# One order for h and its two split parts: group of 4 batches, time, batch

### What is the reference?

```python
h = relu(einsum('ts,bsh->bth', adj, x @ Wg0 + bg0))
h = relu(einsum('ts,bsh->bth', adj, h @ Wg1 + bg1))
for p in range(1, 5):                       # window length
    nw = T // p
    wins = h[:, :nw * p, :].reshape(B * nw, p, H)
    last = lstm_last(Wih[p-1], Whh[p-1], bih[p-1], bhh[p-1], wins)   # zero state, p steps
    h = h.at[:, arange(nw) * p + (p - 1), :].set(last.reshape(B, nw, H))
x = layernorm(x + h)
...
agg = einsum('nm,bmd->bnd', A_hat, x)
h = relu(batchnorm(agg.reshape(-1, d) @ W1.T + b1, g1, be1))
x = layernorm(x + batchnorm(h @ W2.T + b2, g2, be2))
```

### What was edited?

hT, h_hi and h_lo get the shape [group, time, batch in the group]. The two readers of the second graph product (ScalarE for g_hi, VectorE for g_lo) read it with a step of 128 columns, so that g_hi, g_lo, the gates and h of p = 1 have the columns of a group in the order time, batch. The window tiles have the order group, window, batch, in runs of four batches. The transposes take the data of one batch with a step of four elements, and the copy of h for them is one run per partition.

```diff
-        hT = at("hT", 0, [P, B, T])
-        h_hi = at("h_hi", 32, [P, T, B], F32R)
-        h_lo = at("h_lo", 64, [P, T, B], F32R)
+        hT = at("hT", 0, [P, G, T, GB])
+        h_hi = at("h_hi", 32, [P, G, T, GB], F32R)
+        h_lo = at("h_lo", 64, [P, G, T, GB], F32R)
...
         def windows(buf, p, it, s, j):
 
-            return buf[:, bass.ds(tile_start(p, it, s), p * WIN[p]), :].rearrange(
-                "p (w j) b -> p w j b", j=p)[:, :, j, :]
-
-        def windows_bt(buf, p, it, s, j):
-
-            return buf[:, :, bass.ds(tile_start(p, it, s), p * WIN[p])].rearrange(
-                "p b (w j) -> p w j b", j=p)[:, :, j, :]
+            return buf[:, :, bass.ds(tile_start(p, it, s), p * WIN[p]), :].rearrange(
+                "p g (w j) b -> p g w j b", j=p)[:, :, :, j, :]
 
         def tb(ap, p):
-            return ap[:, 0:WIN[p] * B].rearrange("p (w b) -> p w b", b=B)
+            return ap[:, 0:WIN[p] * B].rearrange("p (g w b) -> p g w b", g=G, b=GB)
+
+        def batch_of(ap, k):
+
+            return ap.rearrange("p (t b) -> p t b", b=GB)[:, :, k]
...
-                sp.dma_start(hstage[:, q, :].rearrange("p (b t) -> p b t", b=GB),
-                             hT[:, batches(it, q), :]).then_inc(res_in[q], 16)
+                sp.dma_start(hstage[:, q, :], hT[:, bass.ds(it * Q + q, 1), :, :].rearrange(
+                    "p g t b -> p (g t b)")).then_inc(res_in[q], 16)
...
-                    for part, data in enumerate((x_res[:, q * GB + k, :], hT[:, q * GB + k, :]) if first else
-                                                (res[:, q, cols], hstage[:, q, cols])):
+                    for part, data in enumerate((x_res[:, q * GB + k, :], hT[:, q, :, k]) if first else
+                                                (res[:, q, cols], batch_of(hstage[:, q, :], k))):
                         last = nc.tensor.matmul(bank[q][:, cols], data, ident[:, :], start=part == 0,
                                                 stop=part == 1, is_transpose=True)
...
-                    nc.scalar.activation(g_hi[:, q, :], bank[q][:, :], ACT.Relu).then_inc(g_hi_ready, 1)
+                    nc.scalar.activation(g_hi[:, q, :].rearrange("p (t b) -> p t b", b=GB),
+                                         bank[q][:, :].rearrange("p (b t) -> p t b", b=GB),
+                                         ACT.Relu).then_inc(g_hi_ready, 1)
...
-            def one_parts_at(buf, it, q):
-                return buf[:, :, batches(it, q)].rearrange("p t b -> p b t")
+            def one_at(buf, it, q):
+                return buf[:, bass.ds(it * Q + q, 1), :, :].rearrange("p g t b -> p (g t b)")
 
             def one_full(it, q):
-                o_gate, tanh_c = (x[:, q % 2, :].rearrange("p (b t) -> p b t", b=GB) for x in (go, gg))
                 dve.wait_ge(one.tanh_ready, it * Q + (q + 1))
-                V.tensor_tensor(hT[:, batches(it, q), :], o_gate, tanh_c, ALU.mult).then_inc(one.h_full, 1)
+                V.tensor_tensor(one_at(hT, it, q), go[:, q % 2, :], gg[:, q % 2, :], ALU.mult).then_inc(one.h_full, 1)
 
             def one_hi(it, q):
                 dve.wait_ge(one.h_full, it * Q + (q + 1))
-                V.tensor_copy(one_parts_at(h_hi, it, q), hT[:, batches(it, q), :]).then_inc(one.h_hi, 1)
+                V.tensor_copy(one_at(h_hi, it, q), one_at(hT, it, q)).then_inc(one.h_hi, 1)
 
             def one_lo(it, q):
                 dve.wait_ge(one.h_hi, it * Q + (q + 1))
-                V.tensor_tensor(one_parts_at(h_lo, it, q), hT[:, batches(it, q), :],
-                                one_parts_at(h_hi, it, q).bitcast(F32), ALU.subtract
-                                ).then_inc(one.h_ready.sem, 1)
+                V.tensor_tensor(one_at(h_lo, it, q), one_at(hT, it, q), one_at(h_hi, it, q).bitcast(F32),
+                                ALU.subtract).then_inc(one.h_ready.sem, 1)
 
             def relu_lo(it, q):
                 dve.wait_ge(g_hi_ready, it * Q + (q + 1))
-                V.scalar_tensor_tensor(out=g_lo[:, q, :], in0=bank[q][:, :], scalar=0.0,
-                                       in1=g_hi[:, q, :].bitcast(F32), op0=ALU.max,
+                by_time = lambda x: x.rearrange("p (t b) -> p t b", b=GB)
+                V.scalar_tensor_tensor(out=by_time(g_lo[:, q, :]),
+                                       in0=bank[q][:, :].rearrange("p (b t) -> p t b", b=GB), scalar=0.0,
+                                       in1=by_time(g_hi[:, q, :]).bitcast(F32), op0=ALU.max,
                                        op1=ALU.subtract).then_inc(g_lo_ready, 1)
...
             def h_places(p, it, j, s):
                 if j == p - 1:
-                    return windows_bt(hT, p, it, s, j), windows(h_hi, p, it, s, j), windows(h_lo, p, it, s, j)
+                    return tuple(windows(x, p, it, s, j) for x in (hT, h_hi, h_lo))
                 return tuple(tb(x[:, s, :], p) for x in (hbuf, hs_hi, hs_lo))
```

### Where does the old version spend its time?

The page is one execution under the profiler, slowest core; times in us unless marked ns, Lnnn a source line. Parts: engine busy times, 40 slices in busy tenths (PEclk is TensorE's granted clock), DMA queues, the critical chain, the costliest instruction groups (busy, mean ns, idle before and its releaser), DMA issues.

```text
span 470.4 us, 7063 instructions
## 1 busy us (share of the span) xinstructions
PE 440.3 (94%) x2298; PEld 352.2 (75%) x2298; DVE 354.7 (75%) x713; ACT 300.2 (64%) x530; POOL 14.0 (3%) x20
## 2 busy tenths in 40 slices
PE   8988999976999999999999999999989999999991
PEld 8977988956777877888888888887877665544761
DVE  4598787877388879887888876775657876688786
ACT  2545656563466666666666666665368888792895
POOL 0920000000000000000000000000000000000000
PEclk9999999999799999999999999999999999999997
DMA  8220200008000000000000000000445611000044
GB/s 315 78 91 1 89 0 0 0 0 341 17 1 0 0 0 0 2 0 2 0 0 0 1 0 1 1 0 2 177 171 189 245 68 45 0 1 1 23 157 179
DMA packets 11112, 25.89 MB, mean 55 GB/s; under 512 B 1360, under 2 KB 1360, under 8 KB 10832
## 3 DMA queue, kind: packets, MB, share of 16 engines
q1 hardware_dynamic: 10944, 25.32, 14.4%
q10 hardware_dynamic: 144, 0.26, 0.2%
HBM read 10.90 MB, written 4.19 MB: 32 GB/s over the span
## 4 chain that ended last, share of the span: by engine, by line
PE 62%; DVE 18%; ACT 11%; issue 7%; DMA 1%; DVEq 1%; ACTq 0%
PE bank L342 14%; PE bank L346 14%; PE bank L343 13%; PE bank L537 6%; PE bank L493 4%; PE bank L351 3%; PE bank L465 3%; PE bank L479 3%; ACT x L741 2%; DVE h_hi L822 2%; DVE cell L809 2%; DVE h_lo L826 2%; DVE hT L818 2%; DVE lnst L1056 1%; ACT gg L596 1%
## 5 line engine op out<-in xcount | busy, mean ns | idle before, releaser
L342 PE MATMUL bank<-h_hi,lw_lo 128*128 (+2 forms) x182 | 71.3, 392 | 5.2 <-DVE h_lo L826 3.6
L343 PE MATMUL bank<-h_hi,lw_hi 128*128 (+2 forms) x182 | 70.6, 388 | 0.0
L346 PE MATMUL bank<-h_lo,lw_hi 128*128 (+2 forms) x182 | 70.4, 387 | 0.0
L638 ACT ACTIVATE gg<-cell 128x512 f32<-128x512 f32 (+1 forms) x50 | 30.7, 613 | 57.0 <-DVE cell L890 34.1
L342 PE MATMUL bank<-hs_hi,lw_lo 128*128 128x512 f32 (+1 forms) x128 | 49.3, 385 | 1.7 <-DVE hs_hi L912 1.7
L580 ACT ACTIVATE gi<-bank,lbias 128x512 f32<-128x512 f32 (+1 forms) x66 | 44.1, 668 | 10.4 <-PE bank L346 10.4
L346 PE MATMUL bank<-hs_lo,lw_hi 128*128 128x512 f32 (+1 forms) x128 | 49.9, 390 | 0.0
L343 PE MATMUL bank<-hs_hi,lw_hi 128*128 128x512 f32 (+1 forms) x128 | 48.8, 381 | 0.0
L580 ACT ACTIVATE go<-bank,lbias 128x512 f32<-128x512 f32 (+1 forms) x66 | 44.7, 677 | 0.6 <-PE bank L346 0.6
L342 PEld LDWEIGHTS bank<-h_hi,lw_lo 128*128 128x128 f32 x182 | 34.7, 191 | 13.8 <-DVE h_lo L826 3.8
L580 ACT ACTIVATE gg<-bank,lbias 128x512 f32<-128x512 f32 (+1 forms) x66 | 44.4, 672 | 0.4 <-PE bank L346 0.4
(11 more groups left out here) (113 smaller groups left out, 840.0 us busy)
## 6 DMA issues: line engine op xcount, KB each, us to landing
x_res<-xT_dram SPq DMA_DIRECT2D x1, 4096.0 KB, 12.8
x<-x1s SPq DMA_DIRECT2D x16, 256.0 KB, 2.5
out_dram<-x SPq DMA_DIRECT2D x16, 256.0 KB, 2.0
xt_in<-xT_dram SPq DMA_DIRECT2D x15, 256.0 KB, 3.0
res<-x_res SPq DMA_DIRECT2D x12, 256.0 KB, 2.4
hstage<-hT SPq DMA_DIRECT2D x12, 256.0 KB, 2.5
lw_raw<-lw_dram SPq DMA_DIRECT2D x1, 1792.0 KB, 8.5
mats<-mats_dram SPq DMA_DIRECT2D x1, 384.0 KB, 5.0
```

Of the source, the lines that this page charges most:

```text
L342: nc.tensor.matmul(out, lw_lo[:, wk, cols], hi, start=start, stop=False)
L343: nc.tensor.matmul(out, lw_hi[:, wk, cols], hi, start=False, stop=False)
L346: return nc.tensor.matmul(out, lw_hi[:, wk, cols], lo, start=False, stop=stop)
L638: nc.scalar.activation(gg[:, s, 0:n], cell[:, s, 0:n], ACT.Tanh).then_inc(w.tanh_ready, 1)
```

### What were the times without the change?

| | |
|---|---|
| time, median of 3 | 470.99 us (469.77 to 473.53) |
| the profiled execution's own time | 472.23 us |
| its span | 470.4 us |
| TensorE busy (matmuls) | 440.3 us, 94% of the span |
| VectorE busy | 354.7 us, 75% |
| ScalarE busy | 300.2 us, 64% |
| chain that ended last, by engine | TensorE 62%, VectorE 18%, ScalarE 11%, issue 7% |
| TensorE idle before the first of the three matmuls on h_hi (L342) | 5.2 us, of it 3.6 us put down to h_lo (L826) |

### What was expected?

The prediction took VectorE to set the pace around the first recurrent step and TensorE in the window steps. Its terms, -3.3 - 2.5 - 2 - 0.5 + 1.3 = -7 us, gave 464 us, range 456 to 473.

### What happened to the run time?

Run time went down by 3.3%.

The changed kernel takes 456.42 us (median of four executions, 456.24 to 456.66) against 471.97 us for the kernel before beside it (median of four, 469.77 to 473.53). The ratio is 0.967, with a 95% interval of 0.963 to 0.972: 15.5 us faster. Its profiled span is 454.8 us, against 470.4 us.

A forecast was written before the change was run, and what follows sets the result against it.

The forecast's parts named there:

- All five terms: The forecast's sum: end of the first step -3.3, clock -2.5, graph rounds -2, window steps -0.5, transposes +1.3, together -7 us.
- the graph rounds: TensorE idle 6.2 of 82 us; 12 groups free 11.6 us of VectorE; 2 us gained net expected.
- the window steps: TensorE busy 198.4 of 201 us, so cheaper writes of h, h_hi and h_lo bring 0.5 us at most.
- the deduction for the product: Graph rounds: second product read with a step of 128 columns by two engines, perhaps 0.34 us more each read.
- The end of the one-step LSTM: Chain at 102 to 116 us, VectorE busy 11.6 of 14 us; three to four groups there save about 3.3 us.
- The clock: After TensorE's 3.6 us wait for the last h_lo, clock 0.57 for 8 us costs 3.4 us; 2.5 us should return.
- The transposes: 64 loads of h with a step of four elements, each a guessed seventh longer than 141 ns, add 1.3 us.
- The strongest way to slower: TensorE reading h_hi and h_lo in runs of four: window steps 10 us slower, transposes 5 us, giving 479 us.

### Why was the prediction right in direction and half of the size?

**The main cause.** The kernel became 15.5 us faster mainly because VectorE now makes h_hi and h_lo of the one-step LSTM with all their operands in order in SBUF. h_lo fell from 1326 to 688 ns and h_hi from 771 to 422 ns, 0.99 us in each of 16 groups; h itself was in order before. With the layout kept and these operations (and h) made to step over four elements, at the same 2.8 us a group as before, the kernel took 471.0 us, the time of the kernel before. The prediction named this cause and its size per group (0.97 us).

It said 464 us, range 456 to 473: 7 us gained, where 15.5 were. The measured 456.4 us is inside the range by 0.4 us only, and that is luck, not a sum that held. All five terms were off, each to the side of too little gain or too much loss; the graph rounds (4.3 us short) and the window steps (2.5 us short) are the two that matter.

**The graph rounds: 2 us predicted, 6.3 measured.** The step that failed is the deduction for the product that two engines now read with a step of 128 columns, 0.34 us a read. It costs nothing: 687 ns against 692 on VectorE, 598 against 598 on ScalarE. So the whole 0.99 us a group counted, and TensorE's idle time in the rounds fell from 6.2 to 1.2 us. The 6.2 us were no ceiling either: from the first g_hi to the last the rounds became 7.0 us shorter, and 1.9 us of that is shown as busy time of the same 526 matmuls, whose modelled ends hid short gaps. With 0.34 and 0.63 us of other VectorE work put before h_hi and h_lo in these rounds, the changed kernel took 461.4 us, 5.0 us more. VectorE was spared 12 us there and not all of it became time, since TensorE then had 1.2 us of idle time left.

**The end of the one-step LSTM: 3.3 us predicted, 4.0 measured.** The chain of cell, tanh, h, h_hi and h_lo was read rightly. It holds four groups' worth of h_hi and h_lo, 3.9 us, not a little over three.

**The clock: 2.5 us predicted, 2.9 in the profiled executions.** TensorE's wait for the last h_lo fell from 3.6 to 0.7 us, and the half clock behind it (a mean of 0.57 over 8 us) is gone. It is a cost of its own: the kernel before with 14 more products of zeros in that wait, and VectorE unchanged, kept the clock at 1.00 and took 469.5 us beside 472.7; its window steps took 215.5 us in place of 218.4. The time that the chain itself takes, the 4.0 us above, is the other cost: with 0.34 and 0.63 us of other VectorE work before h_hi and h_lo of the last three groups alone, the changed kernel took 458.9 us, 2.5 us more, in an execution whose clock stayed at 1.00, and up to 462.5 us in others whose mean clock was lower. What no single trace showed is that the clock does not fall equally in each execution: the kernel before spread from 468.8 to 474.1 us with it, the changed kernel only from 456.2 to 456.7 us. In its three executions with the highest mean clock (0.994 and 0.995) the kernel before took 468.8 to 469.1 us, against its median of 472.0 us beside the changed kernel: by the medians too the clock is about 3 of the 15.5 us.

**The window steps: 0.5 us at most predicted, 3.0 measured.** The step that failed is the reading that a TensorE busy for 198.4 of 201 us leaves 2.6 us to win and hardly more. The modelled ends of matmuls (390 ns each, while they follow one another every 0.23 us) cover short gaps. The waits of the weight loads showed them: 3.8 and 3.3 us for hs_lo and hs_hi before, 0.3 us after. With the clock kept up in both, these steps took 215.5 us in the old order and 212.5 us in the new one. With 0.39, 0.21 and 0.38 us of other VectorE work put back before h, h_hi and h_lo of each last step the kernel took 458.6 us, 2.2 us more.

**The transposes: 1.3 us lost predicted, 0.6 measured.** The load with a step of four elements did become longer, from 141 to 196 ns, by more than the seventh guessed. But it runs beside a matmul, so the price was wrong in its form: 32 transposes took 3.83 us in place of 3.68.

**The strongest way to slower fell.** It was that TensorE minds reading its moving data in runs of four elements of 16 bytes. It does not: the matmuls on h_hi last 390 ns on average against 392 before, and follow one another every 0.23 us in both.

Added up, by the spans: 6.3 + 4.0 + 2.9 + 3.0 - 0.6 = 15.6 us. The terms come from one profiled execution of each kernel, so each is good to some tenths of a us.

### What carries over to other kernels?

When one tile is written and read by VectorE on the chain and read by TensorE many times, choose the layout by VectorE: here TensorE's moving reads in runs of 16 bytes were free, and so were reads of PSUM with a step of 128 columns, while each VectorE operation of 512 columns that jumped at every element in SBUF, written or read, cost 0.2 to 0.6 us more. Put the permutation on the read of PSUM. And where TensorE looks 98% busy, read the waits of its weight loads as well, and look at the spread of the executions' clocks before pricing a wait by one trace.

### What did the runs show of the hardware?

- A VectorE operation on 128x512 fp32 with every element of an operand 16 bytes from the last took 1093 ns (h, one operand so) and 1107 ns (h_lo, all three so) against 692 in order, and the copy (both operands so) 640 against 427.
- With two of three operands at a step of 256 bytes h_lo took 1326 ns, and with one of two the copy took 771 ns. At a step of 512 bytes the write of h took 1080 ns; with h read so, h_lo took 1089 and the copy 618 ns.
- In runs of four elements, and then a jump, the cost was that of an ordered row: 693 ns for h, 692 for h_lo and 420 for the copy in the window steps.
- Reads of PSUM with a step of 128 columns (512 bytes) cost neither VectorE (687 ns) nor ScalarE (598 ns) anything.
- A weight load of 128x128 fp32 for a transpose took 196 ns with a step of four elements against 141 in order, and 0.15 us in 32 transposes was all that came of it.
- After a wait of TensorE of 3.0 us the granted clock stayed at 1.00 in one traced execution; after waits of 3.6 and 3.7 us it was at half (1.2 in place of 2.4 GHz) for 6.8 and 10.2 us. By the mean clocks of executions without a trace it varies for one and the same kernel, and with it the time, by about 5 us.
